# Reordered mixer and a top-2 choice on gaps to the maximum in a one-core hybrid block

### What is the reference?

```python
def _mamba2(u, ...):                       # twice: forward, and on flipped tokens
    z, xBC, dt = split(u @ W_in)
    xs, Bm, Cm = split(silu(causal_dwconv1d(xBC, conv_w, conv_b)))   # 4 taps
    dt = softplus(dt + dt_bias); dA = exp(dt * -exp(A_log)); dtx = dt * xs
    h = dA_t * h + dtx_t * B_t;  y_t = h . C_t                       # scan over tokens
    y = (y + D * xs) * silu(z)
    y = y * rsqrt(mean(y * y) + 1e-5) * norm_w
    return y @ W_out
x = gate(batchnorm((y1 + y2) @ fc_out_w)) * x + x
t = tokens(x)
t = t + attention(ln(t))
def ffn(x):                                # x = ln(t)
    router_probs = softmax(x @ router_w + router_b)
    top_p, top_i = top_k(router_probs, 2)
    top_p = top_p / sum(top_p)
    expert_out = einsum('bnd,edc->bnec', x, expert_w) + expert_b
    return sum_k(top_p[k] * expert_out[top_i[k]])
t = t + ffn(ln(t))
```

### What was edited?

Projection 3 is issued ahead of the decay sums, its taps are scaled and added earlier on ScalarE and POOL, and state copies, skip products and mean squares change places. The choice of two experts takes the gaps of the logits to their maximum: the second maximum is found among the gaps and is itself the difference that is exponentiated, ScalarE takes exponentials of all gaps, and the weights are these times the reciprocal sum, kept where an expert is first or second. After attention, half 0's variance stands ahead of half 1's attention, and its route ahead of half 1's centring. Declarations of tiles and semaphores are left out here.

```diff
--- before.py
+++ after.py
...
@@ -248,7 +247,7 @@
         mixed_bank = [bank[4], bank[3]]
         PE_TAPS = [0, 1, 2, 3]
         DVE_TAPS = [4, 5, 6, 7, 8]
-        PROJ_ORDER = [0, 2, 1, 3]
+        PROJ_ORDER = [0, 2, 3, 1]
 
         def blocks(ap):
             return ap.rearrange("p (k q) -> p k q", q=Q)
@@ -319,11 +318,11 @@
                 steps(i)
             keep(0, 0)
             steps(5)
-            steps(6)
-            keep(0, 1)
             add_tap3(1)
             add_tap3(2)
+            keep(0, 1)
             add_tap3(3)
+            steps(6)
             steps(7)
             keep(1, 0)
             keep(1, 1)
@@ -433,17 +432,16 @@
                 act.activation(hst[:, d, bh, :], h_ps[:, d, bh, :], ACT.Copy).then_inc(S["h_copied"], 1)
 
             silu(0)
+            raw_copy(3)
             silu(1)
             turn_copy(0, 0)
             turn_copy(0, 1)
+            centre_tap(3)
             silu(2)
-            raw_copy(3)
-            centre_tap(3)
+            other_taps(3)
             state_copy(0, 0)
             turn_copy(1, 0)
             turn_copy(1, 1)
-            other_taps(3)
-            state_copy(0, 1)
             silu(3)
             act.preload_act_table_set("natural_log_exp_and_others")
 
@@ -462,12 +460,13 @@
 
             act.wait_ge(S["eps_ready"], 1)
             square(0)
+            state_copy(0, 1)
             rms(0)
             square(1)
             rms(1)
             state_copy(1, 0)
+            square(2)
             state_copy(1, 1)
-            square(2)
             rms(2)
             square(3)
             rms(3)
@@ -522,6 +521,10 @@
                 act.activation(l2[:, bh, :], router_bank[bh][:, 0:L], ACT.Ln, bias=eps[:, :]).then_inc(S["l2_ready"], 1)
                 act.wait_ge(S["l2_ready"], bh + 1)
                 act.activation(l2r[:, bh, :], l2[:, bh, :], ACT.Exp, scale=-0.5).then_inc(S["l2r_ready"], 1)
+
+            def gap_exp(bh):
+                act.wait_ge(S["gap_ready"], bh + 1)
+                act.activation(gexp[:, bh, :, :], gap[:, bh, :, :], ACT.Exp).then_inc(S["gexp_ready"], 1)
 
             def second_exp(bh):
                 act.wait_ge(S["diff_ready"], bh + 1)
@@ -545,12 +548,14 @@
             for b in range(BQ, B):
                 probabilities(b)
             ln2_square(0)
+            ln2_root(0)
             inverse_sums(1)
-            ln2_root(0)
             ln2_square(1)
+            gap_exp(0)
+            second_exp(0)
             ln2_root(1)
-            second_exp(0)
             w_copy(0)
+            gap_exp(1)
             second_exp(1)
             store_copy(0)
             store_copy(1)
@@ -735,6 +740,7 @@
 
             project(0)
             project(2)
+            project(3)
             decay_sums()
             decays(0)
             project_folded()
@@ -742,7 +748,6 @@
             decays(1)
             prefix_rows(0)
             products(0)
-            project(3)
             decays(2)
             skipped(0)
             products(1)
@@ -759,27 +764,27 @@
             outputs(2)
             states(0, 1)
             decays(5)
+            mean_squares(0)
             products(4)
             prefix_rows(1)
             skipped(3)
             outputs(3)
-            mean_squares(0)
             decays(6)
             products(5)
             skipped(4)
             outputs(4)
             states(1, 0)
-            mean_squares(1)
             decays(7)
             products(6)
+            mean_squares(1)
             skipped(5)
             outputs(5)
             products(7)
             skipped(6)
             outputs(6)
+            skipped(7)
             states(1, 1)
             mean_squares(2)
-            skipped(7)
             outputs(7)
 
             def mixer_out(d, bh):
@@ -793,8 +798,8 @@
                     mm.then_inc(S["o_done"], 1)
 
             mixer_out(0, 0)
+            mean_squares(3)
             mixer_out(0, 1)
-            mean_squares(3)
             mixer_out(1, 0)
             keep_warm(1, 6)
             mixer_out(1, 1)
@@ -1003,20 +1008,19 @@
             for b in range(BQ, B):
                 less_max(b)
             centre2(0)
+            variance2(0)
             attend(1)
-            variance2(0)
             route_bias(0)
-            centre2(1)
             route(0)
-            keep_warm(2, 2)
-            variance2(1)
             experts(0)
             experts(1)
+            centre2(1)
+            experts(2)
+            experts(3)
+            variance2(1)
+            keep_warm(2, 3)
             route_bias(1)
-            experts(2)
             route(1)
-            experts(3)
-            keep_warm(4, 3)
             weights_turned(0)
             experts(4)
             experts(5)
@@ -1262,14 +1266,14 @@
                 dve.wait_ge(S["router_done"], bh + 1)
                 dve.tensor_reduce(top1[:, bh, :], logits[bh], AX_X, ALU.max).then_inc(S["top1_ready"], 1)
 
-            def find_is1(bh):
+            def find_gap(bh):
                 dve.wait_ge(S["top1_ready"], bh + 1)
-                dve.tensor_tensor(is1[:, bh, :, :], logits[bh], over(top1, bh), ALU.is_equal)\
-                   .then_inc(S["is1_ready"], 1)
+                dve.tensor_tensor(gap[:, bh, :, :], logits[bh], over(top1, bh), ALU.subtract).then_inc(S["gap_ready"], 1)
 
             def find_rank1(bh):
-                dve.wait_ge(S["is1_ready"], bh + 1)
-                dve.tensor_tensor(rank1[:, bh, :, :], is1[:, bh, :, :], rank, ALU.mult).then_inc(S["rank1_ready"], 1)
+                dve.wait_ge(S["gap_ready"], bh + 1)
+                dve.scalar_tensor_tensor(rank1[:, bh, :, :], gap[:, bh, :, :], 0.0, rank, ALU.is_equal, ALU.mult)\
+                   .then_inc(S["rank1_ready"], 1)
 
             def find_best1(bh):
                 dve.wait_ge(S["rank1_ready"], bh + 1)
@@ -1282,17 +1286,16 @@
 
             def find_rest(bh):
                 dve.wait_ge(S["pick1_ready"], bh + 1)
-                dve.scalar_tensor_tensor(rest[:, bh, :, :], pick1[:, bh, :, :], MASKED, logits[bh],
+                dve.scalar_tensor_tensor(rest[:, bh, :, :], pick1[:, bh, :, :], MASKED, gap[:, bh, :, :],
                                          ALU.mult, ALU.add).then_inc(S["rest_ready"], 1)
 
-            def find_top2(bh):
+            def find_diff(bh):
                 dve.wait_ge(S["rest_ready"], bh + 1)
-                dve.tensor_reduce(top2[:, bh, :], rest[:, bh, :, :], AX_X, ALU.max).then_inc(S["top2_ready"], 1)
+                dve.tensor_reduce(diff[:, bh, :], rest[:, bh, :, :], AX_X, ALU.max).then_inc(S["diff_ready"], 1)
 
             def find_is2(bh):
-                dve.wait_ge(S["top2_ready"], bh + 1)
-                dve.tensor_tensor(diff[:, bh, :], top2[:, bh, :], top1[:, bh, :], ALU.subtract).then_inc(S["diff_ready"], 1)
-                dve.tensor_tensor(is2[:, bh, :, :], rest[:, bh, :, :], over(top2, bh), ALU.is_equal)\
+                dve.wait_ge(S["diff_ready"], bh + 1)
+                dve.tensor_tensor(is2[:, bh, :, :], rest[:, bh, :, :], over(diff, bh), ALU.is_equal)\
                    .then_inc(S["is2_ready"], 1)
 
             def find_rank2(bh):
@@ -1312,26 +1315,24 @@
                 dve.wait_ge(S["psum2_ready"], bh + 1)
                 dve.reciprocal(w1[:, bh, :], psum2[:, bh, :]).then_inc(S["w1_ready"], 1)
 
-            def find_w2(bh):
+            def find_wexp(bh):
                 dve.wait_ge(S["w1_ready"], bh + 1)
-                dve.tensor_tensor(w2[:, bh, :], w1[:, bh, :], p2[:, bh, :], ALU.mult).then_inc(S["w2_ready"], 1)
-                dve.tensor_tensor(wfirst[:, bh, :, :], pick1[:, bh, :, :], over(w1, bh), ALU.mult)\
-                   .then_inc(S["wfirst_ready"], 1)
+                dve.wait_ge(S["gexp_ready"], bh + 1)
+                dve.tensor_tensor(wexp[:, bh, :, :], gexp[:, bh, :, :], over(w1, bh), ALU.mult).then_inc(S["wexp_ready"], 1)
 
             def find_pick2(bh):
                 dve.wait_ge(S["best2_ready"], bh + 1)
                 dve.tensor_tensor(pick2[:, bh, :, :], rank2[:, bh, :, :], over(best2, bh), ALU.is_equal)\
                    .then_inc(S["pick2_ready"], 1)
 
-            def find_second(bh):
+            def find_either(bh):
                 dve.wait_ge(S["pick2_ready"], bh + 1)
-                dve.wait_ge(S["w2_ready"], bh + 1)
-                dve.tensor_tensor(wsec[:, bh, :, :], pick2[:, bh, :, :], over(w2, bh), ALU.mult).then_inc(S["wsec_ready"], 1)
+                dve.tensor_tensor(either[:, bh, :, :], pick1[:, bh, :, :], pick2[:, bh, :, :], ALU.add).then_inc(S["either_ready"], 1)
 
             def find_weights(bh):
-                dve.wait_ge(S["wsec_ready"], bh + 1)
-                dve.wait_ge(S["wfirst_ready"], bh + 1)
-                dve.tensor_tensor(wtok[:, bh, :, :], wsec[:, bh, :, :], wfirst[:, bh, :, :], ALU.add).then_inc(S["w_ready"], 1)
+                dve.wait_ge(S["either_ready"], bh + 1)
+                dve.wait_ge(S["wexp_ready"], bh + 1)
```

(43 more changed lines are left out.)

### What did one profiled run look like?

One profiled execution on the slowest core, in us unless ns is written; L12 is line 12 of the kernel. 1 busy time (PEld: TensorE's weight loads), 2 busy tenths in 40 slices (PEclk: granted clock), 3 DMA queues, 4 the chain that ended last, 5 costly groups with the idle time before them and its releaser, 6 DMA issues.

```text
span 95.1 us, 1886 instructions
## 1 busy us (share of the span) xinstructions
PE 82.5 (87%) x713; PEld 53.9 (57%) x713; DVE 59.4 (62%) x153; ACT 40.1 (42%) x91; POOL 22.7 (24%) x33
## 2 busy tenths in 40 slices
PE   5999997997995699977956979999977799999890
PEld 1478665462753366733612557686654565587880
DVE  1349968999895377184344436644901689999910
ACT  5040569957381923404445876242385340101111
POOL 6050008949159502950000000000000000090000
PEclk9999999999999955699999999999999999589998
DMA  1991000000000000000000000000000000000100
GB/s 27 421 398 74 0 0 0 0 0 0 7 3 0 7 0 0 0 0 7 0 0 0 3 0 0 7 0 0 0 0 7 0 0 0 0 0 28 38 28 28
DMA packets 1305, 2.57 MB, mean 27 GB/s; under 512 B 144, under 2 KB 784, under 8 KB 1296
## 3 DMA queue, kind: packets, MB, share of 16 engines
q1 hardware_dynamic: 1152, 2.31, 6.3%
q10 hardware_dynamic: 144, 0.14, 0.5%
HBM read 2.19 MB, written 0.26 MB: 26 GB/s over the span
## 4 chain that ended last, share of the span: by engine, by line
PE 65%; DVE 12%; ACT 11%; issue 5%; POOL 4%; DVEq 0%; POOLq 0%; ACTq 0%
PE banks L568 7%; PE banks L946 6%; PE banks L977 5%; PE banks L733 4%; PE banks L586 4%; POOL pre L315 4%; DVE pre L1114 4%; PE banks L903 3%; DVE lmat L1121 3%; PE banks L668 2%; PE banks L720 2%; PE banks L685 2%; PE banks L655 2%; PE banks L791 2%; PE banks L967 2%
## 5 line engine op out<-in xcount | busy, mean ns | idle before, releaser
L344 POOL TENSOR_TENSOR lmat<-lmat 128x512 f32<-128x512 f32 x2 | 2.5, 1292 | 41.4 <-DVE lmat L1343 41.4
L1121 DVE TENSOR_TENSOR_SCAN lmat<-banks,data 128x512 f32<-128x512 f32 x8 | 9.7, 1216 | 3.5 <-PE banks L668 3.5
L568 PE MATMUL banks<-warm 128*128 128x512 bf16 x29 | 9.9, 472 | 1.2 <-DVE warm L1034 1.2
L685 PE MATMUL banks<-s 16*128 16x128 f32 x64 | 4.3, 342 | 2.1 <-ACT s L423 1.6
L298 POOL TENSOR_TENSOR data<-pa,dt_dir 128x512 f32<-128x512 f32 x4 | 4.0, 1039 | 8.3 <-DVE dt_dir L1097 8.3
L946 PE MATMUL banks<-pd,h 32*128 32x256 f32 x32 | 6.0, 507 | 0.0
L568 PEld LDWEIGHTS banks<-warm 128*128 128x128 bf16 x29 | 3.0, 116 | 4.7 <-issue 2.3
L1127 DVE TENSOR_TENSOR mmat<-banks,lmat 128x512 f32<-128x512 f32 x8 | 5.3, 667 | 0.4 <-PE banks L685 0.4
L1343 DVE TENSOR_TENSOR lmat<-banks,wtok 128x256 f32<-128x256 f32 (+1 forms) x12 | 5.4, 504 | 0.1
L977 PE MATMUL banks<-pa,lmat 128*128 128x128 f32 x40 | 5.1, 275 | 0.0
L685 PEld LDWEIGHTS banks<-s 16*128 16x128 f32 x64 | 2.8, 198 | 3.8 <-issue 3.8
(11 more groups left out here) (202 smaller groups left out, 191.6 us busy)
## 6 DMA issues: line engine op xcount, KB each, us to landing
pc<-in_pc SPq DMA_DIRECT2D x1, 962.5 KB, 6.1
pb<-in_pb SPq DMA_DIRECT2D x1, 446.0 KB, 3.8
pd<-in_pd SPq DMA_DIRECT2D x1, 336.0 KB, 6.5
x<-in_x SPq DMA_DIRECT2D x1, 256.0 KB, 3.1
out<-fin SPq DMA_DIRECT2D x4, 64.0 KB, 1.6
pa<-in_pa ACTq DMA_DIRECT2D x1, 133.5 KB, 3.3
```

The source lines that it names most:

```text
L568: pe.matmul(bank[scratch][:, :], warm[:, 0:P], warm[:, :], start=True, stop=True)
L685: mm = pe.matmul(g_ps[:, q, :], s1[r, d, bh, at], c if d == 0 else back(c), start=True, stop=True)
L1121: dve.tensor_tensor_scan(lmat[:, i, :], dab_bank, data1[:, i, :, :].rearrange("p q t -> p (q t)"), 0.0, ALU.mult, ALU.add).then_inc(S["sca ...
```

### How fast was the old version?

| | value |
|---|---|
| time, median of 2 | 100.72 us (98.35 and 103.09) |
| profiled execution, its own time | 96.86 us |
| its span | 95.1 us |
| mean granted PE clock | 0.942 |

### What did the forecast say?

It took a serial chain through four engines as the mixer's first limit; 3.9 us gained in the mixer less 0.7 lost in the router gave 3.2 off 100.7, forecast 97.5 us, range 93.8 to 100.6.

### What happened to the run time?

The kernel now needs 1.5% more time.

| | before | after |
|---|---|---|
| time, median | 100.95 us (42 executions, 96.68 to 109.03) | 98.69 us (43 executions, 97.53 to 108.37) |
| ratio after / before | | 1.0148, 95% interval 1.011 to 1.0185 |
| profiled execution, its own time | 96.86 us | 99.09 us |
| its span | 95.1 us | 97.3 us |
| its mean granted PE clock | 0.942 | 0.891 |

What follows compares the result with a forecast made beforehand.

Steps and rivals of the forecast that it cites:

- The mixer, forecast at 3.9 us: Mixer: products about 0.9 us earlier, mean squares off the decay path about 2.4, square before state copy 0.6; about 3.9 us.
- the 0.6 that was set for them: Mixer: each of the two mean squares, 1.22 us at half clock, was to take 0.6 us at full clock.
- The router's new order, forecast at 0.5 us earlier for half 0 and 0.7 later at the end: Router: first maximum 1.7 us forward, half 0's weights only 0.5 earlier; end of stage about 0.7 us later.
- One reason given for it: Router: masking gaps in SBUF would join the VectorE steps stretched beside POOL's halving sums, about 0.3 us more.
- Net gain: 3.9 - 0.7 = 3.2 us: Whole kernel: mixer gain of 3.9 us less router loss of 0.7, so 3.2 us of 100.7.
- The way to the other side: Clock falls in mixer (gain 1.2) and over tail (10 us of PE work stretches by 3): 103 us; slower 0.12.

### Why was the prediction wrong?

**The main cause.** The change takes away the four warm-up matmuls that stood between the experts of half 0 and the turn of its weights, and PE drops to half clock behind that place (at 76.2 us) and, in the profiled execution, does not get back before the end. A warm-up matmul is one whose result nobody reads; half 0 is the first of the two halves in which the kernel works through its images. The last stage, from the weights of half 0 to the last output copy, is mostly PE's own work, and it stretches from 12.7 to 20.2 us. Taking the four away from the kernel with the mixer's part alone, and nothing else, stretched this stage from 12.6 to 19.5 us and moved the median from 92.45 to 99.06 us. Putting four back into the whole change gave 93.19 in one of four executions and a median of 96.77; nine gave 93.02 and 93.28 in two of four. Full clock from start to end was seen only in kernels that have the four: in 9 of 16 executions, over four kernels. With them gone it was seen in none of 47 (43 of the whole change, four of the mixer's part).

**The mixer, forecast at 3.9 us: right in kind and nearly in size.** Issuing the projection of direction 1 earlier let the products of group 4 start without a wait, and the mean squares ran outside the way to the next decays at 0.70 us in place of 1.22. From `a_tok` to the first statistics behind the mixer the two traces differ by 4.3 us, and the mixer's part alone took 92.45 us, where the fastest executions of the kernel before take 96.7. The forecast read the low clock there as lasting from about 33 to 38 us; it lasted until 39.7, 6.8 us in all, and the mean squares at full clock took 0.70 us, not the 0.6 that was set for them.

**The router's new order, forecast at 0.5 us earlier for half 0 and 0.7 later at the end: right as far as it went.** The weights of half 0 came 0.4 us earlier than with the mixer's part alone (61.07 and 61.48 us, counted in both from the start of the step `a_tok` on VectorE, which stands behind the loads). At full clock the whole change, with its extra warm-ups, ran in 93.0 to 93.3 us, and the mixer's part alone in 92.3 to 92.9: the order, the arithmetic and the extra warm-ups together cost 0.1 to 0.9. At half clock, with the four warm-ups missing in both, the last output copy came 81.25 us behind that step with the router's change and 81.02 without it. One reason given for it was wrong: masking the gaps on SBUF was not stretched by the sums on POOL. It took 0.21 us, since it ran before them; the two steps that were stretched (1.01 and 1.19 us) were as many, and lost as much, as before.

**The step that failed: "Net gain: 3.9 - 0.7 = 3.2 us".** The sum has no term for the clock of the last stage. It counted the low stretch in the mixer as something to win, and took the last stage at the clock that the kernel before had there, though the diff takes out four of the six warm-ups behind attention. What that cost: the 40 matmuls that add expert outputs took 275 ns each in the kernel before and 421 in the kernel after, 5.8 us for these alone; the whole stage behind the weights of half 0 became 7.4 us longer, although the kernel before had itself 3.4 us of low clock in it. The way to the other side did name a low clock over the tail, but at 3 us and together with one in the mixer; the tail alone cost more than twice that and was enough to turn the sign. 4.7 gained up to the weights of half 0, less 7.4 lost behind them, is a loss of 2.7 from `a_tok` to the last output copy; 0.5 of earlier loads in the execution that was profiled makes 2.2, the difference of the spans (97.3 and 95.1). The forecast of 97.5 us lies near the median of 98.69, but that is luck. The 3.2 us were taken from 100.7, the median of two executions of the kernel before, while the rows behind them come from an execution of 96.86 us; from there they give 93.7, which is near the 93.0 to 93.3 of the whole change where warm-ups were put back and the clock held. The change was called a gain, and by the ratio of 1.0148 it is a loss.

**What stays open.** Without the four warm-ups the clock was lost each time, but they do not suffice to keep it. With them, the mixer's part alone held full clock in four of four executions; with the new arithmetic in the old order it was two of four, with the whole change one of four, and with nine warm-ups two of four: 6 of 8 in the old order after attention, 3 of 8 in the new. Whether the new order thus costs clock by itself is not shown. Which of these differences is more than chance, with four executions each and on two chips, the runs don't tell. Nor do they tell what about the four matters. The 0.54 us without PE work before the fall is not shown to be the trigger: with the four taken out of the kernel with the mixer's part alone, the clock fell at 75.7 us after nearly 4 us in which PE was busy almost without a break, and in the kernel before it fell near 80.7 us while the four ran, and came back near 84.1. And of the 21 executions of the changed kernel at a mean clock of 0.93 no trace exists; their median of 98.18 us is only 0.9 below the 99.1 of the other group.

### What carries over to other kernels?

A warm-up matmul whose result nobody reads is work with a price: before it is dropped or moved, look up what PE does on either side of it and what the stage behind it would take at half clock. Where that stage is PE's own work, the price is the whole stretch: 6.9 us more in the last stage when nothing but four matmuls was taken out, which had taken 1.04 us in the timeline. And when a large reorder gains in one stage, time its parts alone and read the granted clock of each execution: here the mixer's part alone was 4.3 us faster than the fastest executions of the kernel before, and the part after attention alone never ran under 103.4 us, where the kernel before reached 97.0 beside it.

### What did the runs show of the hardware?

Being busy did not always give PE its clock back. In the profiled execution of the changed kernel, from 76.2 us to the end of its work, 18.7 us later, PE was busy for 16.57 of 17.00 us in the stretch from 78 on and stayed at 0.50 throughout. The Trainium skill, page "TensorE: Matmul & The Clock Gate", section "What's actually happening", says that the default state is throttled and that activity releases the throttle; its table gives full clock after a busy stretch. By that rule the low stretch would have been short. The trace disagrees where busy means that PE is never idle: it went through weight loads and float32 matmuls of 128 and 256 columns almost without a break and stayed at half clock, and the measurement decides. Other low stretches did end under work: those of the kernel before lasted 6.8 us in the mixer and 3.4 near the end, and with nine warm-ups added the clock fell near 81.2 us and was back near 91.4, while the same kind of work ran. What tells the one from the other, no run here shows.

VectorE steps that read two operands in SBUF were held up beside a sum on POOL: 1.01 and 1.19 us for steps that take 0.22 elsewhere, each ending about 0.1 us behind one of the two sums of some 1.25 us, while a reduction (78.67 us, 0.22) was not held up. The Trainium skill, page "GPSIMD Engine Reference", section "Specifications", names contention with VectorE instructions that have two SBUF inputs; the trace agrees, since the steps that were stretched have two and the reduction has one.
